# Stores, sums, banks and normalising rearranged in the last convolution of a four-stage kernel

## The diff under test

- `THIRDS_BY_ACT`: ScalarE's queue issues the third-row copies of step 10 as well as those of step 11, and normalises the whole image before it issues them.
- SyncE stores image 0 around half b of step 9's halo, image 1 and the first half of image 2 between the halos of steps 10 and 11; the last stores are shared by both queues.
- More PSUM banks in the last layer; the statistics of images 2 and 3 get banks 2 and 6. The last two transposes, the sums of images 2 and 3 and the scale of image 2 stand earlier in the lists.
- In step 11, cut in six pieces, VectorE writes the float32 copy of pieces 1, 2 and 5 into `DSC`, and the low part of pieces 2 and 5; GpSimd does the other low parts.

```diff
-L3_STAT_BANK = 2
+L3_STAT_BANK = (2, 6)
...
-L3_BANKS = [(3, 4, 5, 0, 1)[n % 5] for n in range(2 * NCH)]
-L3_BANKS += [(6, 7, 4, 5, 0, 1, 3)[n % 7] for n in range(2 * NCH)]
+L3_BANKS = [3, 4, 5, 0, 1, 3, 4, 5, 0, 1, 2, 3, 4, 5, 0, 1]
+L3_BANKS += [(7, 6, 2, 3, 4, 5, 0, 1)[n % 8] for n in range(2 * NCH)]
...
-THIRDS_BY_ACT = ((0, 0), (11, 0), (11, 1),)
+THIRDS_BY_ACT = ((0, 0), (10, 0), (10, 1), (11, 0), (11, 1))
...
+    if g == 11:
+        return [(0, 2), (2, 2), (4, 1), (5, 1), (6, 1), (7, 1)]
...
+LAST_FULL = tuple(FIRST_PIECE[11] + k for k in (1, 2, 5))
+LAST_LOW = tuple(FIRST_PIECE[11] + k for k in (2, 5))
...
 # SyncE
-        for g in range(8, 11):
-            load_ones(SLOT[g])
-            halos(g)
-        for i in range(0, NCH, 2):
-            sp.wait_ge(x_new, X_NEW_AT["c", 9, i + 1])
-            sp.dma_start(out[1][:, i * CH:(i + 2) * CH], x_chunk(1, i, 2)
-                         ).then_inc(out_done, 16)
+        load_ones(SLOT[8])
+        halos(8)
+        load_ones(SLOT[9])
+        halos(9, lambda: store_half(0, 0))
+        store_half(0, QUAD)
+        load_ones(SLOT[10])
+        halos(10)
+        store_half(1, 0)
+        store_half(1, QUAD)
+        store_half(2, 0)
         halos(11)
-        for i in range(NCH):
-            sp.wait_ge(x_new, X_NEW_AT["c", 11, i])
-            sp.dma_start(out[NB - 1][:, i * CH:(i + 1) * CH], x_chunk(NB - 1, i)
-                         ).then_inc(out_done, 16)
+        store(NB - 1, 0)
+        store(NB - 1, 4, 1)
+        store(NB - 1, 6, 1)
...
 # GpSimd
-        low_parts(9)
+        low_parts(9, 0, 4)
+        scale_and_bias(14)
+        low_parts(9, 4)
...
-        for g in range(10, 12):
-            scale_and_bias(g + 4)
-            low_parts(g)
+        low_parts(10)
+        scale_and_bias(15)
+        low_parts(11)
...
 # ScalarE
-        for g in range(9, 11):
+        for g in range(9, 12):
             normalise(g)
-        store(0)
-        slot_free(11)
-        for k in range(4):
-            normalise_piece(FIRST_PIECE[11] + k)
-        last_thirds(0)
-        normalise_piece(FIRST_PIECE[11] + 4)
-        last_thirds(1)
-        store(2)
+            if g >= 10:
+                last_thirds(g, 0)
+                last_thirds(g, 1)
+        store(2, 4)
+        store(2, 6)
+        store(NB - 1, 2)
+        store(NB - 1, 5, 1)
+        store(NB - 1, 7, 1)
...
 # VectorE
-        last_updates(9, 0, None)
+        conv_update(9, 0)
+        conv_update(9, 1)
         mlp_chunk(3, 7)
         aggregate(15)
+        conv_update(9, 2)
         deviation(15)
+        conv_update(9, 3)
         variance(15)
         last_updates(9, QUAD, None)
...
+        for m in LAST_FULL[:2]:
+            last_full(m)
+        last_low(LAST_LOW[0])
+        last_updates(10, 0, None)
+        last_full(LAST_FULL[2])
+        last_low(LAST_LOW[1])
+        last_updates(10, QUAD, None)
...
 # TensorE
-        tiles(8, 0)
-        group_mean(14)
+        tiles(8, 0, lambda: group_mean(14))
...
-        tiles(9, 0)
-        results(3, 6, 6)
+        tiles(9, 0, lambda: results(3, 6, 6))
+        results(3, 7, 7)
         last_centres(9, 4, 7)
-        results(3, 7, 7)
-        tiles(9, QUAD, lambda: group_mean(15))
-        group_variance(15)
+        group_mean(15)
+        tiles(9, QUAD, lambda: group_variance(15))
```

More of the change, by code:

```diff
@@ L83, with fulls, lows, lows_by_dve @@
 FIRST_PIECE = {g: PIECE_OF[g, 0] for g in range(12)}
+LAST_FULL = tuple(FIRST_PIECE[11] + k for k in (1, 2, 5))
+LAST_LOW = tuple(FIRST_PIECE[11] + k for k in (2, 5))
+def fulls(m):
+    return m - sum(k < m for k in LAST_FULL)
+def lows(m):
+    return m - sum(k < m for k in LAST_LOW)
+def lows_by_dve(m):
+    return sum(k < m for k in LAST_LOW)
 ORDER = [("c", g, i) for g in range(8) for i in range(NCH)]
@@ L89 @@
 ORDER += [("c", 8, i) for i in range(QUAD, NCH)] + [("y", 3, i) for i in range(3, 7)]
-ORDER += [("c", 9, i) for i in range(QUAD)] + [("y", 3, 7)]
-ORDER += [("c", 9, i) for i in range(QUAD, NCH)]
+ORDER += [("c", 9, 0), ("c", 9, 1), ("y", 3, 7)]
+ORDER += [("c", 9, i) for i in range(2, NCH)]
 ORDER += [("c", g, i) for g in range(10, 12) for i in range(NCH)]
@@ L166, in bass_program @@
     CWF = at("CWF", XY_OFF, [P, 3, CWN], F32)
+    DSC = [at(f"DSC{k}", XY_OFF + k * 2 * CH * 4, [P, 2 * CH], F32) for k in range(3)]
     CWT = at("CWT", CW_OFF, [P, 2, 3, CWN], F16)
@@ L190, in stat_psum @@
     def stat_psum(n, col):
-        k = 0 if n == 13 else L3_STAT_BANK if n > 13 else STAT_BANK
+        k = 0 if n == 13 else L3_STAT_BANK[n - 14] if n > 13 else STAT_BANK
         return PS[:, k * CH + col:k * CH + col + 1]
@@ L237, in bass_program @@
     lo_ok = sem("lo_ok")
+    xn_dve, lo_dve = sem("xn_dve"), sem("lo_dve")
     cross_mm = sem("cross_mm")
@@ L253, in bass_program, with wait_lows @@
     ty_mm = sem("ty_mm")
+    def wait_lows(engine, m):
+        engine.wait_ge(lo_ok, lows(m))
+        if lows_by_dve(m) > 0:
+            engine.wait_ge(lo_dve, lows_by_dve(m))
     def shifted_rows(queue, s, rows, src_rows, by, t0, nt, shift, signal):
@@ L298, in _, with halos @@
         load_image(3, 0, NT, x3_in)
-        def halos(g):
+        def halos(g, between=None):
             s = SLOT[g]
@@ L304, in halos @@
             sp.wait_ge(zero_ok[s], 2 if g < 8 else 4)
-            sp.wait_ge(lo_ok, PIECE_OF[g, QUAD] + 1)
+            wait_lows(sp, PIECE_OF[g, QUAD] + 1)
             halo_columns(sp, s, 0, NT // 2, halo_a[s])
@@ L309, in halos @@
                 halo_thirds(sp, s, 0, NT // 2, halo_a[s])
-            sp.wait_ge(lo_ok, PIECE_OF[g, NCH - 1] + 1)
+            if between is not None:
+                between()
+            wait_lows(sp, PIECE_OF[g, NCH - 1] + 1)
             halo_columns(sp, s, NT // 2, NT, halo_b[s])
@@ L338, in _, with store, store_half @@
             load_w2(e)
-        for g in range(8, 11):
-            load_ones(SLOT[g])
-            halos(g)
-        for i in range(0, NCH, 2):
-            sp.wait_ge(x_new, X_NEW_AT["c", 9, i + 1])
-            sp.dma_start(out[1][:, i * CH:(i + 2) * CH], x_chunk(1, i, 2)
-                         ).then_inc(out_done, 16)
-        halos(11)
-        for i in range(NCH):
-            sp.wait_ge(x_new, X_NEW_AT["c", 11, i])
-            sp.dma_start(out[NB - 1][:, i * CH:(i + 1) * CH], x_chunk(NB - 1, i)
-                         ).then_inc(out_done, 16)
-        sp.wait_ge(out_done, 16 * (NPR * (NB - 1) + NCH))
+        def store(b, i, n=2):
+            sp.wait_ge(x_new, X_NEW_AT["c", 8 + b, i + n - 1])
+            sp.dma_start(out[b][:, i * CH:(i + n) * CH], x_chunk(b, i, n)).then_inc(out_done, 16)
+        def store_half(b, i):
+            store(b, i)
+            store(b, i + 2)
+        load_ones(SLOT[8])
[8 more added lines that the diff above has]
+        store_half(2, 0)
+        halos(11)
+        store(NB - 1, 0)
+        store(NB - 1, 4, 1)
+        store(NB - 1, 6, 1)
+        sp.wait_ge(out_done, 16 * (NPR * NB + 2))
     @block.gpsimd
@@ L380, in low_part @@
             s = SLOT[g]
-            pool.wait_ge(xn_ok, m + 1)
+            if m in LAST_LOW:
+                return
+            if m in LAST_FULL:
+                k = LAST_FULL.index(m)
+                pool.wait_ge(xn_dve, k + 1)
+                full = DSC[k]
+            else:
+                pool.wait_ge(xn_ok, fulls(m + 1))
+                full = SCR[:, fulls(m) % 2]
             pool.wait_ge(hi_ok, m + 1)
@@ L384, in low_part @@
             pool.tensor_tensor(XN[s][:, 1, rows, 1:NJ + 1],
-                               SCR[:, m % 2, 0:n * CH].rearrange("p (t j) -> p t j", j=NJ),
+                               full[:, 0:n * CH].rearrange("p (t j) -> p t j", j=NJ),
                                XN[s][:, 0, rows, 1:NJ + 1], ALU.subtract).then_inc(lo_ok, 1)
@@ L491, in normalise_piece @@
                            bias=SC[:, k, 1:2], scale=SC[:, k, 0:1]).then_inc(hi_ok, 1)
-            if m >= 2:
-                act.wait_ge(lo_ok, m - 1)
-            act.activation(SCR[:, m % 2, 0:n * CH], src, ACT.Identity,
+            if m in LAST_FULL:
+                return
+            c = fulls(m)
+            if c >= 2:
+                act.wait_ge(lo_ok, c - 1)
+            act.activation(SCR[:, c % 2, 0:n * CH], src, ACT.Identity,
                            bias=SC[:, k, 1:2], scale=SC[:, k, 0:1]).then_inc(xn_ok, 1)
@@ L664, in _, with store, last_thirds @@
             last_result(1, dh)
[L666 to L673, removed]
+        def store(b, i, n=2):
+            act.wait_ge(x_new, X_NEW_AT["c", 8 + b, i + n - 1])
+            act.dma_start(out[b][:, i * CH:(i + n) * CH], x_chunk(b, i, n)
+                          ).then_inc(out_done, 16)
+        def last_thirds(g, half):
+            s = SLOT[g]
             act.wait_ge(pads_ok[s], 2)
             act.wait_ge(zero_ok[s], 4)
-            act.wait_ge(conv_mm, 2 * NCH * (HAD[11] + 1))
-            act.wait_ge(lo_ok, PIECE_OF[11, NCH - 1 if half else QUAD] + 1)
```

(52 more changed lines are left out.)

## The computation

```python
def _gn(v, G=4, eps=1e-05):
    B_, C_, H_, W_ = v.shape
    g = v.reshape(B_, G, C_ // G, H_, W_)
    m = jnp.mean(g, axis=(2, 3, 4), keepdims=True)
    s = jnp.var(g, axis=(2, 3, 4), keepdims=True)
    return ((g - m) / jnp.sqrt(s + eps)).reshape(v.shape)
...
x = x + _L0_conv_ref(_gn(x), L0_conv_weight, L0_conv_bias)
x = x + _L1_conv_ref(_gn(x), L1_conv_weight, L1_conv_bias)
x = x + _L2_conv_ref(_gn(x), L2_conv_w1, L2_conv_b1, L2_conv_w2, L2_conv_b2)
x = x + _L3_conv_ref(_gn(x), L3_conv_weight, L3_conv_bias)
return x
```

## Baseline

| | |
|---|---|
| time, median of 3 (lowest to highest) | 566.34 us (565.69 to 567.6) |
| profiled execution: time, span | 566.28 us, 564.5 us |
| PE, DVE, ACT, POOL busy | 91%, 66%, 52%, 30% of the span |
| stores of `out`, issued by ScalarE | 8 of 512 KB, median 5.2 us to landing |
| L973 MATMUL, sides of the tiles, whole kernel | 288, mean 385 ns |

### Profiler output for the unedited kernel

The page is one execution under the profiler, slowest core; times in us unless marked ns, Lnnn a source line. Parts: engine busy times, 40 slices in busy tenths (PEclk is TensorE's granted clock), DMA queues, the critical chain, the costliest instruction groups (busy, mean ns, idle before and its releaser), DMA issues.

```text
span 564.5 us, 9154 instructions
## 1 busy us (share of the span) xinstructions
PE 515.9 (91%) x3374; PEld 259.3 (46%) x3374; DVE 372.4 (66%) x637; ACT 295.7 (52%) x363; POOL 170.5 (30%) x188
## 2 busy tenths in 40 slices
PE   0779999996989999999999999999999989998874
PEld 0434444563544444444444444444444445864431
DVE  4889999987866394194193293292358388898523
ACT  2699988553734453353353362352346646886430
POOL 4679888886470000000000000000000000587430
PEclk9799999997899999999999999999999999999988
DMA  8845655543020221021022012012132300054778
GB/s 318 345 109 144 155 136 137 134 124 150 1 75 1 75 75 75 0 74 74 0 74 74 2 73 74 10 64 74 35 115 75 138 12 2 1 133 109 241 229 330
DMA packets 14168, 57.41 MB, mean 102 GB/s; under 512 B 3116, under 2 KB 3244, under 8 KB 11052
## 3 DMA queue, kind: packets, MB, share of 16 engines
q1 hardware_dynamic: 12396, 51.39, 28.5%
q10 hardware_dynamic: 1740, 5.58, 2.8%
HBM read 30.03 MB, written 8.39 MB: 68 GB/s over the span
## 4 chain that ended last, share of the span: by engine, by line
PE 61%; DVE 16%; ACT 7%; POOL 5%; DMA 3%; SPq 3%; issue 3%; ACTq 0%; DVEq 0%; POOLq 0%
PE PS L1097 26%; PE PS L1071 25%; DVE X L735 6%; DVE ST L696 5%; PE PS L973 3%; SPq L262 3%; POOL XN L384 3%; ACT SCR L494 2%; ACT XN L489 2%; PE PS L1028 2%; DMA X<-x 2%; DMA HALO<-XN 2%; PE PS L1127 2%; PE PS L966 1%; DVE SM L711 1%
## 5 line engine op out<-in xcount | busy, mean ns | idle before, releaser
L1071 PE MATMUL PS<-XT,W1S 128*128 (+1 forms) x768 | 171.7, 382 | 2.8 <-POOL XT L433 2.5
L1097 PE MATMUL PS<-HID,W2S 128*128 128x512 f16 x720 | 159.5, 379 | 1.6 <-DVE W2S L760 1.6
L535 ACT ACTIVATE SCR<-PS,CONST 128x512 f32<-128x512 f32 x128 | 87.2, 687 | 64.5 <-PE PS L1071 28.0
L1071 PEld LDWEIGHTS PS<-XT,W1S 128*128 128x128 f16 x768 | 75.5, 99 | 92.2 <-issue 5.9
L1097 PEld LDWEIGHTS PS<-HID,W2S 128*128 128x128 f16 x720 | 70.4, 98 | 82.9 <-issue 1.8
L384 POOL TENSOR_TENSOR XN<-SCR,XN 128x1024 f16<-128x1024 f32 (+1 forms) x61 | 100.5, 1671 | 24.3 <-ACT SCR L494 24.1
L760 DVE SCALAR_TENSOR_TENSOR W2S<-W2F,W2S 128x2048 f16<-128x2048 f32 x10 | 22.9, 2291 | 114.6 <-ACT W2S L531 114.6
L361 POOL MEMSET XN<- 128x128 f16 x6 | 2.8, 460 | 304.3 <-PE PS L1097 304.0
L696 DVE BATCH_NORM_STATS2 ST<-X 128x6 f32<-128x512 f32 x128 | 81.6, 682 | 9.4 <-DMA X<-x 8.2
L489 ACT ACTIVATE XN<-X,SC 128x1024 f16<-128x1024 f32 (+1 forms) x61 | 64.2, 1052 | 32.1 <-POOL SC L375 23.2
L973 PE MATMUL PS<-XN,CWT 64*64 64x512 f16 x288 | 68.5, 385 | 8.1 <-DMA HALO<-XN 8.1
(11 more groups left out here) (52 smaller groups left out, 482.4 us busy)
## 6 DMA issues: line engine op xcount, KB each, us to landing
W1F<-w SPq DMA_DIRECT2D x10, 1024.0 KB, 4.8
W2F<-w SPq DMA_DIRECT2D x10, 1024.0 KB, 4.8
HALO<-XN SPq DMA_DIRECT2D x48, 129.9 KB
HALO<-XN SPq DMA_DIRECT2D x48, 121.8 KB
X<-x SPq DMA_DIRECT2D x2, 2048.0 KB, 18.8
out<-X ACTq DMA_DIRECT2D x8, 512.0 KB, 5.2
HALO<-XN SPq DMA_DIRECT2D x42, 64.9 KB
HALO<-XN SPq DMA_DIRECT2D x42, 60.9 KB
```

The costliest lines, as they stand in the source:

```text
L535: act.activation(SCR[:, ft % 2, 0:CH], bank(ft % G_RING), ACT.Gelu, bias=BT[:, ds(e * FT + ft, 1)], scale=1.0 / (XS * WS)).then_inc(gelu_o ...
L1071: mm = pe.matmul(bank(ft % G_RING), W1S[:, w, h * NF + ft * P:h * NF + (ft + 1) * P], rhs, start=(n == 0), stop=(n == 3 * DH - 1))
L1097: mm = pe.matmul(bank(G2_BANK + h), W2S[:, w, ft * NW + h * P:ft * NW + (h + 1) * P], HID[slot][:, part, ft], start=(ft == 0 and part == 0 ...
```

## On the chip

New time over old: 0.988, so faster.

The changed kernel takes 559.86 us (median of 6 runs, 558.8 to 561.66) against 566.38 us before (median of 6, 565.69 to 567.6): a ratio of 0.988, 95% interval 0.986 to 0.9899. The time fell by 6.5 us; 559.5 us was forecast.

The account below looks back on a forecast made before the run. TensorE was taken to bound most of the last convolution; 1.7 + 0.9 + 1.4 + 0.5 = 4.5 us there and 2.3 us of stores at the end, together 6.8 us, gave 559.5 us, range 555 to 564.5 us.

Parts of the forecast that it names:

- The wait for a bank: Last convolution: TensorE waits once, 1.4 us, for a PSUM bank; an extra bank was to remove it.
- Step 10's halo stop: TensorE's 0.9 us stop at step 10 should go: image 0 stored earlier, half the copies leaving through ScalarE.
- Image 3's scale 3.6 us sooner: Ahead of step 11: last transpose and mean about 4 us sooner, so the scale is expected near 527 us, not 530.56.
- The other reason given for the late halo: Step 11's halo also late because step 10's sixteen copies hold SyncE's queue for 14.74 us while image 0 is stored.
- Sharing the normalising: Image 3 ahead of step 11: sharing the normalising saves perhaps 1.5 us more up to the first halo.
- The stores ahead of step 11's halo: SyncE's wait for image 2's update and 1 MB of stores keep about 2 us of the 3.7 us stop.
- Half a microsecond off the slow matmuls: Behind step 11's stop: most of the slow 0.63 us matmuls, costing about 2 us, stay; 0.5 us comes off.
- The end 2.3 us shorter: Behind the last update, 5.7 us go to stores; image 2's half stored before and two queues take off 2.3 us.
- The way to end slower: Stores ahead of the halos delay step 11's first tiles 8 us, no store gained at the end: about 569 us; slower 0.09.

## Review

### Why the time came out where the prediction had it

The kernel went from 566.38 to 559.86 us by two gains of about equal size. One is that TensorE stands less in the last layer, for a PSUM bank, for sums and for step 10's halo: the last update ends 3.3 us sooner. Putting the sums, the transposes and the PSUM banks of the last layer back, and nothing else, gave back 2.8 us (562.62 us). The other is 3.0 us behind the last update: image 2's stores leave ScalarE's queue sooner. In the kernel before, they left at 550.09 us, 8.7 us ahead of the last update's end, and with image 3's they were still draining 5.73 us behind it. With the old kernel's last normalising piece moved ahead of ScalarE's copies, and no other change, they left 12.8 us ahead, the stretch fell to 2.77 us, and the time fell by 2.9 us (563.52 us). In the changed kernel the DMA share from 555 to 560 us is 0.56, and 1.03 in the kernel before.

The forecast was 559.5 us from a sum of 4.5 us on TensorE and 2.3 us at the end. Counted from a common mark ahead of the last layer, TensorE gave 3.34 us and the end 3.02 us. The total is nearly right because the terms' errors cancel. Term by term:

- The wait for a bank, 1.4 us: right. It is gone, and comes back as 1.4 us when the old sums and banks are put back.
- Step 10's halo stop, 0.9 us: right in size. The change of ScalarE's list alone, put into the old kernel, removes it, and so do the earlier sums, banks and VectorE's share of the normalising with the old lists and stores. Of the forecast's two reasons, image 0's earlier stores and half of the copies on ScalarE's queue, neither is needed for it.
- Image 3's scale 3.6 us sooner (near 527 us for 530.56): 3.5 us, measured from the mark. The mechanism held. The other reason given for the late halo, step 10's copies on SyncE's queue, weighed little: in the kernel before, ScalarE's copies for half a left at 538.59 us and SyncE's at 538.93 us, and with half of step 10's copies moved to ScalarE's queue the stop ahead of step 11 stayed at 3.72 us.
- Sharing the normalising saves perhaps 1.5 us up to the first halo: wrong. With ScalarE and GpSimd alone normalising image 3, the kernel took 557.99 us, no more than with VectorE's share, and SyncE's halo copies started at the same place (38.25 us from the mark; 38.36 us with it). Half a was normalised only 0.9 us sooner. VectorE's share stands ahead of step 10's updates, and SyncE's store ahead of the halo waits for those updates, so what sharing saves in normalising was not what the copies waited for.
- The stores ahead of step 11's halo keep about 2 us of the 3.7 us stop: the mechanism was right, the cost was put too small. 3.34 us stayed, so the term gave 0.4 us for the forecast 1.7 us. With image 2's first half stored behind the halo and not ahead, the stop was 0.85 us and the time 557.4 us. The stop takes the clock with it: 3.34 us of standing was followed by seven groups of matmuls of 0.63 us, 2.34 us by six, 0.85 us by none. What the new stores gain elsewhere is spent here: with the old order of all stores the time was 559.89 us, as image 0's stores then held ScalarE's queue, and ScalarE began to normalise image 3 2.0 us later.
- Half a microsecond off the slow matmuls: nothing came. From step 11's first tile to the last update's end it took 11.9 us before and after. In its place the two waits for sums shrank from 1.1 to 0.4 us, which the forecast had left out. So TensorE's sum was 0.4 + 0.9 + 1.4 + 0.7 = 3.4 us, about the 3.34 us measured.
- The end 2.3 us shorter, because image 2's half is stored before the halo and two queues share the last stores: this step's reason failed, although its size was near (3.0 us), which is luck. With the old order of stores and all else changed, the end stayed at 2.81 us, and the time at 559.89 us. Whether the new stores alone would shorten it too, no run shows. What all the kernels agree on is the lead of image 2's stores, the time from their leaving to the last update's end: the stretch is 5.73 us at a lead of 8.7 us, 3.08 to 3.71 us at 10.9 to 11.3 us, and 2.71 to 2.82 us at 12.2 us or more. The last piece ahead of ScalarE's copies gives that lead by itself. With the old lists and stores, and the sums, banks and VectorE's share kept, the end was 3.08 us; there the last piece, shared with VectorE, held half b's copies for 1.65 us and not for 4.6 us.
- The way to end slower, 8 us of delay by the stores ahead of the halo: the cost is real, but about 2.5 us (559.86 to 557.4 us). Its 569 us doesn't follow from the forecast's own terms: 6 us more of delay and no 2.3 us at the end give 559.5 + 6 + 2.3 = 567.8 us.

One thing stays open: the parts don't add up quite. The sums and banks (2.68 us of tail when put back) and all of ScalarE's new list (3.27 us when put into the old kernel) make 5.95 of 6.36 us. Whether the remaining 0.4 us belongs to a part or to the comparison of single executions was not tried.

### What to carry to other kernels

At the end of a kernel, count back from the last compute instruction: large stores must leave early enough that only the last result's own store is left, so look at what stands ahead of them in their engine's list, which may be a small compute piece that a chain of copies waits for. Don't put a store that waits for compute, and a megabyte of it, in front of copies that the main engine is waiting for; behind them it cost 1.0 us at the end and saved 4.2 us ahead. A part of a change that looks like its point (here the stores between halos, and VectorE's share of the normalising) can bring nothing, because a gain in one list is spent in another, while one that looks like bookkeeping carries half the gain, and runs with one part put back tell.

### What the runs showed of the hardware that was not expected

VectorE and GpSimd took longer over their normalising where they did it at the same time. In the changed kernel's timeline VectorE's float32 copies of 1024 and 512 elements took 1.26 us together while GpSimd stood idle, and a single copy of 512 took 0.98 us while GpSimd subtracted; GpSimd's own subtraction of 1024 took 2.52 us where VectorE's subtraction overlapped its start (533.03 us), and 2.07 us elsewhere.

```profile
530.05 1.26 DVE L976 TENSOR_SCALAR DSC<-X,SC 128x1024 f32<-128x1024 f32 x2
531.23 2.07 POOL L433 TENSOR_TENSOR XN<-SCR,XN 128x1024 f16<-128x1024 f32 x1 [2.49 <-ACT SCR L548]
...
533.03 0.82 DVE L985 TENSOR_TENSOR XN<-DSC,XN 128x512 f16<-128x512 f32 x1 [1.72 <-ACT XN L540]
...
533.25 2.52 POOL L433 TENSOR_TENSOR XN<-DSC,XN 128x1024 f16<-128x1024 f32 x1
...
535.74 2.38 POOL L433 TENSOR_TENSOR XN<-SCR,XN 128x512 f16<-128x512 f32 x2
536.16 0.98 DVE L976 TENSOR_SCALAR DSC<-X,SC 128x512 f32<-128x512 f32 x1
537.24 1.42 DVE L985 TENSOR_TENSOR XN<-DSC,XN 128x512 f16<-128x512 f32 x1
```

The Trainium skill's page "SBUF — State Buffer", section "SBUF: two separate sides", says that the two engines share one pair of ports: a GpSimd instruction, or a VectorE instruction in a two-port performance mode or (against a GpSimd instruction that reads SBUF) with two inputs in SBUF, holds it until it ends while the other engine waits. The trace agrees in kind: the slow ones are those that overlap in normalising, while a subtraction of 1024 beside VectorE's updates, which read PSUM, took 2.07 us (at 521.44 us).

The same code in the first layer ran at a granted clock of 1.00 in one execution and of 0.66 in another (32 to 36 us), which moved the whole rest of the kernel by 1.66 us. A difference of a microsecond between two profiles is therefore best read from a mark behind such a stretch.
